# A two-layer graph network on one core: one barrier-free block ahead of the count pass, and edge sums with the one-hot matrix as weight

## The chip, the cores and the metric

The kernel runs on one core of a Trainium2 chip. The metric is the device time in microseconds (us), a median of three runs. The engines are TensorE (PE, its weight loads PEld), VectorE (DVE), ScalarE (ACT), GpSimd (POOL) and SyncE (SP), which here only issues DMA transfers.

## The reference

6250 nodes with 128 features, 200000 directed edges (src, dst) sorted by dst, 16 features an edge. One GCN network of two convolutions, then one GIN layer with edge messages; both outputs are added to x.

```python
h = relu(layernorm(x))                       # per node
# L0: twice: h @ W.T, sum over edges and self loops with dinv[src]*dinv[dst], + b,
#     graph-wide layernorm * g + be, relu;          x = x + result
# L1: h = relu(layernorm(x))
e = relu(bn(edge_attr @ ee_w1 + ee_b1)) @ ee_w2 + ee_b2
h = h + segment_sum(e, dst)
z = h + segment_sum(h[src], dst)
z = relu(bn(z @ mlp_w1 + b1)); z = relu(bn(z @ mlp_w2 + b2));   x = x + z
```

## The kernel before, in words

**Blocks.** The program is a row of blocks. Inside a block each engine runs its own list and waits only on named semaphores; all engines meet at the end of each block.

**Start.** A first block (L252) loads the constants, all parameters and the edge lists and computes from them, on one partition, the end of each tile of 128 or 256 edges; it also checks that dst is sorted (`falls`, `flags`). The second block (L360) spreads these rows over all partitions with K=1 matmuls (L393, copies L446), and finds by counting on VectorE (`count_tiles`, L451) the tile in which each window begins (`tile_of`, 50 counts of 782 cells), the tile of each wide step (7 of 782), of each narrow step (16 of 1563) and of each unit (4 of 1563). In the same block GpSimd subtracts a mean from 20 chunks of edge features (L572), TensorE sums them and their 16x16 products (`gram`, L409 and L414; a chunk's buffer is loaded again when its `gram` is done, four buffers), GpSimd gathers 50 tiles of dst (`get_tiles`, L565) into two buffers of ten, from which VectorE counts in-degrees (L511, L513), and x is centred by whole-array VectorE instructions (`center`, L200 to L204). At its end the edge weights of the batch norm are made (L523 to L552). The third block (L609 to L680) gathers 7 wide and 16 narrow blocks of 128 step rows (L617), turns them on TensorE (L663) and copies them out on ScalarE. Then x is scaled (L209), written to a table in DRAM (L760) and turned (L769, L777).

**Count pass** (L890 to L1032): one-hot matrices of bf16 made by VectorE (L1027, L1031) are multiplied by TensorE (L1012) into counts per (window of 16 nodes, source) which ScalarE takes out.

**Dense passes** (`dense_pass`, three of them, 136 chunks each). A chunk is 6 or 7 source slices: ScalarE turns counts into fp32r (L1184 in pass 0, L1187 in passes 1 and 2), TensorE multiplies them as moving operand of 368 columns with the high and low part of the node table as weights (`add_chunk`, L1264, 12.25 matmuls a chunk on average). Passes 0 and 1 carry an edge group of four steps with most chunks, 118 in pass 0 and 102 in pass 1. The group's work: `feature_products` (L1274), ScalarE's relu over 128x1024 cells (L1176), VectorE's one-hot of dst against 64 node numbers (`make_onehot`, L1200), `sum_messages` (L1286: the message is the weight, the one-hot of 64 columns moves, fp32, two matmul records for each product), and `add_sums` on VectorE (L1214: four adds of 128x64 from PSUM into `acc_edge`, one waiting for the other). A window of EWIN = 64 nodes gives 98 windows and 782 + 97 steps, 220 groups. The order of one TensorE turn is add_chunk(n), sum_messages(n-1), feature_products(n); a ring of three chunk buffers lies between ScalarE and TensorE.

**Between the passes** (`gcn_nodes`, `add_edges`, `start_layer`): product with the layer's matrix, norms, table write, transposes. In the end `gin_mlp` and `finish`.

Of the kernel before, what the change touches and what calls it, by code (L numbers as in the profile page):

```python
# [25 lines left out]
EWIN = 64  # L26
# [57 lines left out]
ROWS = ("L0_gnn_b1", "L0_gnn_g1", "L0_gnn_be1", "L0_gnn_b2", "L0_gnn_g2", "L0_gnn_be2",  # L84
        "L1_gnn_ee_b1", "L1_gnn_ee_g1", "L1_gnn_ee_bb1", "L1_gnn_ee_b2")
# [11 lines left out]
def program(nc, A, out):  # L97
    whole = ExitStack()
    with whole:
# [47 lines left out]
        rows = sb("rows", [P, len(ROWS), DIM])  # L147
        cols = sb("cols", [P, len(COLPARS)])
        mats = sb("mats", [P, len(MATS), DIM])
        ew1 = sb("ew1", [EDIM, DIM])  # L150
# [4 lines left out]
        wcol_row = sb("wcol_row", [1, SLOTS], I32)  # L155
        tile_row = sb("tile_row", [1, SLOTS], I32)
        dst_steps = sb("dst_steps", [P, SLOTS, 2], BF16)
        zeros_bf = sb("zeros_bf", [P, 512], BF16)
# [3 lines left out]
        def rowpar(name, parts=WINDOW):  # L162
            return rows[0:parts, ROWS.index(name), :]

# [57 lines left out]
        first = ExitStack()  # L222
        step_row = sb("step_row", [1, BSLOTS // (2 * BATCH) * ROWLEN], I32, first)
# [9 lines left out]
        node_id = sb("node_id", [WINDOW, WINDOWS], F32, prelude)  # L233
        lookup = sb("lookup", [WINDOW, WINDOWS + 1], F32, prelude)
# [5 lines left out]
        dst_all = acc[0:WINDOW, 0:HROWS].bitcast(I32)  # L240
        dst_next = acc[0:WINDOW, HROWS:2 * HROWS].bitcast(I32)
        falls = acc[0:WINDOW, 2 * HROWS:3 * HROWS]
        node_cells = nodes[:].rearrange("p w d -> p (w d)")
        src_all, upper = node_cells[:, 0:HROWS].bitcast(I32), node_cells[:, HROWS:2 * HROWS]
        one_row = spare[0:1].rearrange("p w d -> p (w d)")
        last_dst, end_wide = (one_row[:, k * TILES:(k + 1) * TILES] for k in range(2))
        end_narrow, tile_iota = (one_row[:, 3 * TILES + k * NTILES:3 * TILES + (k + 1) * NTILES] for k in range(2))
        last_int, end_int = (acc_edge[0:1, k * TILES:(k + 1) * TILES].bitcast(I32) for k in range(2))
        last_narrow = acc_edge[0:1, 2 * TILES:2 * TILES + NTILES]
        narrow_int = acc_edge[0:1, 2 * TILES + NTILES:2 * TILES + 2 * NTILES].bitcast(I32)  # L250
        s_const, s_par, s_x, s_dst, s_falls, s_falls_all = sems("const", "par", "x", "dst", "falls", "falls_all")
        with nc.Block() as block:  # L252
            @block.sync
            def _(sp):
                sp.dma_start(last_int, A["dst_last"]).then_inc(s_const, 16)
                sp.dma_start(tile_iota, A["tile_iota"]).then_inc(s_const, 16)
                sp.dma_start(narrow_int, A["dst_last_narrow"]).then_inc(s_const, 16)
                sp.dma_start(dst_all, A["dst"].rearrange("(p c) -> p c", p=WINDOW)).then_inc(s_dst, 16)
                sp.dma_start(dst_next, A["dst_next"].rearrange("(p c) -> p c", p=WINDOW)).then_inc(s_dst, 16)
                sp.dma_start(src_all, A["src"].rearrange("(p c) -> p c", p=WINDOW)).then_inc(s_dst, 16)  # L260
                for n, t in (("ident", ident), ("node_iota", node_iota), ("step_iota", step_iota),
                             ("node_id", node_id), ("next_node", next_node), ("general_shift", general_shift)):
                    sp.dma_start(t[:], A[n]).then_inc(s_par, 16)
                for k, n in enumerate(ROWS):
                    sp.dma_start(rows[:, k, :], A[n].unsqueeze(0).broadcast_to([P, DIM])).then_inc(s_par, 16)
                for k, n in enumerate(MATS):
                    sp.dma_start(mats[:, k, :], A[n]).then_inc(s_par, 16)
                sp.dma_start(ew1[:], A["L1_gnn_ee_w1"]).then_inc(s_par, 16)
                for k, n in enumerate(COLPARS):
                    sp.dma_start(cols[:, k:k + 1], A[n].unsqueeze(1)).then_inc(s_par, 16)  # L270
                sp.wait_ge(s_par, 16 * (6 + len(ROWS) + len(MATS) + 1 + len(COLPARS)))
# [317 lines left out]
        def arena_part(at, shape):  # L589
            size = 1  # L590
            for n in shape:
                size *= n
# [989 lines left out]
```

## Time and profile before

| | |
|---|---|
| median of three runs | 3020.91 us (3020.25 to 3021.78) |
| the profiled execution: device time, span | 3023.17 us, 3021.4 us |
| start, up to the count pass | 0 to 389 us |
| count pass | 389 to 1131 us |
| dense pass 0 with edge groups | 1135 to 1754 us |
| dense pass 1 with edge groups | 1842 to 2418 us |
| last table write, dense pass 2 without groups, MLP, finish | 2562 us to the end |
| busy over the span | PE 69%, DVE 50%, ACT 50%, POOL 6% |

Shares over the whole span are means over stages with different limits; a stage has to be read by itself. A matmul's duration contains its drain, so the pace of TensorE is read from start to start. Where the name of a tile says acc, it can be one of the temporary rows that share its memory.

### The profile page before, as it was taken

How to read it: one execution, taken by the hardware profiler on the slowest of the kernel's cores; microseconds unless marked ns; L12 is line 12 of the kernel's file. 1: busy time of each engine (PE TensorE's matmuls, PEld its weight loads, DVE VectorE, ACT ScalarE, POOL GpSimd, SP SyncE). 2: the span in 40 equal slices, each digit the busy share in tenths (PEclk: the TensorE clock that was granted, in tenths of full speed). 3: DMA queues.
4: the chain of work that ended last, by engine and by line, in shares of the span. 5: the costliest groups of instructions: out<-in, count | busy, mean ns of one | idle time of the engine just before them, and what ended most of it. 6: DMA issues, size and time to landing. Idle time of an engine off the chain costs nothing. (4 is left out here: it accounts for less than half of the span.)

```text
span 3021.4 us, 49343 instructions
## 1 busy us (share of the span) xinstructions
PE 2090.9 (69%) x15249; PEld 1822.6 (60%) x15251; DVE 1507.1 (50%) x4011; ACT 1501.1 (50%) x1737; POOL 172.1 (6%) x98
## 2 busy tenths in 40 slices
PE   3841245555555556999999943999999922499961
PEld 1420133333333336999999943999999912499941
DVE  5974589999999982333333251333333056100001
ACT  0000101234566665666666723666666900599970
POOL 1584100000000000000000000000000010000000
PEclk9975589999999997999999976999999966799985
DMA  3321100011112224222222204222222220443303
GB/s 111 128 82 54 53 7 22 35 46 49 65 71 79 80 84 146 78 78 78 78 78 79 73 3 149 78 78 78 78 78 78 95 69 23 172 157 134 148 1 85
DMA packets 134266, 238.54 MB, mean 79 GB/s; under 512 B 24287, under 2 KB 109894, under 8 KB 127555
## 3 DMA queue, kind: packets, MB, share of 16 engines
q1 hardware_dynamic: 126580, 226.69, 21.5%
q0 software_dynamic: 7504, 9.47, 1.1%
q8 instruction: 108, 1.77, 0.2%
q14 instruction: 74, 0.61, 0.1%
HBM read 179.94 MB, written 56.06 MB: 78 GB/s over the span
## 5 line engine op out<-in xcount | busy, mean ns | idle before, releaser
L1264 PE MATMUL bank<-ring,parts 128*128 128x368 f32 x4998 | 909.3, 337 | 95.1 <-ACT ring L1187 75.3
L1264 PEld LDWEIGHTS bank<-ring,parts 128*128 128x128 f32 x4998 | 838.3, 190 | 124.6 <-issue 98.3
L1012 PE MATMUL bank<-hot_key,hot_low 128*128 128x400 bf16 x1968 | 405.0, 352 | 335.2 <-DVE hot_key L1031 285.4
L1031 DVE TENSOR_SCALAR hot_key<-key_iota,key_steps,worth_steps 128x400 bf16<-128x400 bf16 x1968 | 599.5, 379 | 0.0
L1187 ACT ACTIVATE ring<-raw 128x2208 fp32r<-128x2208 uint8 (+1 forms) x272 | 556.5, 2080 | 12.6 <-DMA raw<-counts 9.5
L1012 PEld LDWEIGHTS bank<-hot_key,hot_low 128*128 128x128 bf16 x1968 | 275.4, 145 | 465.3 <-issue 437.1
L1286 PEld LDWEIGHTS bank<-onehot,edge_msg 128*128 128x128 f32 x3520 | 427.0, 193 | 8.2 <-ACT edge_msg L1176 8.2
L1200 DVE TENSOR_TENSOR onehot<-node_iota,dst_steps 128x512 f32<-128x512 f32 x220 | 152.3, 692 | 555.0 <-PE bank L1286 554.9
L1286 PE MATMUL bank<-onehot,edge_msg 128*128 128x64 f32 x3520 | 421.2, 273 | 7.6 <-ACT edge_msg L1176 7.6
L1176 ACT ACTIVATE edge_msg<-bank 128x1024 f32<-128x1024 f32 x220 | 225.8, 1026 | 369.2 <-PE bank L1274 369.2
L960 ACT ACTIVATE staged<-bank 128x400 uint16<-128x400 f32 x391 | 196.2, 502 | 427.1 <-PE bank L1012 417.5
L1184 ACT ACTIVATE ring<-raw 128x2208 fp32r<-128x2208 uint8 (+1 forms) x136 | 282.3, 2076 | 6.6 <-DMA raw<-counts 5.7
L1214 DVE TENSOR_TENSOR acc<-acc,bank 128x64 f32 x880 | 192.9, 219 | 111.6 <-PE bank L1286 12.7
L962 ACT ACTIVATE bank<-empty 128x400 f32<-128x400 bf16 x391 | 197.7, 506 | 0.0
L1194 DVE TENSOR_TENSOR acc<-acc,bank 128x368 f32<-128x368 f32 x51 | 27.3, 535 | 340.1 <-PE bank L1264 339.9
L1027 DVE TENSOR_TENSOR hot_low<-low_iota,low_steps 128x1024 bf16<-128x1024 bf16 x246 | 168.8, 686 | 13.5 <-PE bank L1012 9.2
L1274 PE MATMUL bank<-edge_w,attr_ring 17*128 17x128 f32 x3520 | 161.9, 298 | 16.6 <-DMA attr_ring<-in_attr_tiles 16.6
L1274 PEld LDWEIGHTS bank<-edge_w,attr_ring 17*128 17x128 f32 x3520 | 119.6, 187 | 32.5 <-DMA attr_ring<-in_attr_tiles 17.9
L1400 POOL TENSOR_TENSOR edge_bias<-rows,indeg 125x6400 f32<-125x6400 f32 x1 | 10.9, 10885 | 2089.8 <-POOLq L113 2089.8
L196 ACT ACTIVATE stat<-stat 125x50 f32<-125x50 f32 x2 | 0.5, 244 | 233.9 <-DVE stat L188 233.9
L1228 DVE TENSOR_TENSOR parts<-table_sb,parts 128x768 fp32r<-128x768 f32 (+1 forms) x24 | 23.4, 975 | 127.9 <-ACT parts L1169 127.9
L1421 PE MATMUL bank<-mats,acc 128*125 128x128 f32 x100 | 16.9, 344 | 92.4 <-PEq L1339 88.5
(215 smaller groups left out, 1129.3 us busy)
## 6 DMA issues: line engine op xcount, KB each, us to landing
raw<-counts SPq DMA_DIRECT2D x51, 2300.0 KB, 8.4
counts<-staged SPq DMA_DIRECT2D x97, 400.0 KB
attr_ring<-in_attr_tiles SPq DMA_DIRECT2D x880, 16.0 KB, 1.7
feat<-in_edge_attr SPq DMA_DIRECT2D x20, 625.0 KB
table<-nodes SPq DMA_DIRECT2D x3, 3125.0 KB
table_sb<-table SPq DMA_DIRECT2D x18, 384.0 KB, 3.5
nodes<-in_x SPq DMA_DIRECT2D x1, 3125.0 KB
x_rows<-in_x SPq DMA_DIRECT2D x1, 3125.0 KB
```

What stands on the lines that cost most here:

```text
L960: nc.scalar.activation(staged[:, half, k], unit_banks(n), ACT.Copy).then_inc(s_staged, 1)
L962: nc.scalar.activation(unit_banks(n + UNITRING - 1), empty[:], ACT.Copy).then_inc(s_clear, 1)
L1012: last = nc.tensor.matmul(flat_banks[:, bass.ds(at, BLOCK)], hot_low[:, h, :, k], hot_key[:, h, k, :], start=False, stop=False, skip_group ...
L1027: v.tensor_tensor(hot_low[:, h], low_iota[:], low_steps[:, bass.ds(first_step, BATCH)].unsqueeze(1) .broadcast_to([P, P, BATCH]), ALU.is_e ...
L1031: last = v.tensor_scalar(hot_key[:, h, k, :], key_iota[:], key_steps[:, bass.ds(i * (2 * BATCH) + (h * BATCH + k), 1)], worth_steps[:, bas ...
L1176: nc.scalar.activation(edge_msg[:].rearrange("p r c d -> p r (c d)"), banks[:, 2:6, 0:2 * DIM], ACT.Relu).then_inc(s_msg, 1)
L1184: nc.scalar.activation(to, src, ACT.Copy, accum_out=found[:, n:n + 1])\
L1187: nc.scalar.activation(to, src, ACT.Copy).then_inc(s_acts, 1)
L1214: v.tensor_tensor(part, part, bank[6 + e % 2][:, r * EWIN:(r + 1) * EWIN], ALU.add).then_inc(s_adds, 1)
L1264: last = nc.tensor.matmul(bank[g % 2][:, 0:GCOLS], parts[:, at + s, part, :], ring[:, n % CRING, s, :], start=(k == s == part == 0), stop= ...
L1274: last = nc.tensor.matmul(banks[:, 2 + r, c * DIM:(c + 1) * DIM], attr_ring[rows_here, e % 2, c * P:(c + 1) * P], edge_w4[rows_here, :], s ...
L1286: last = nc.tensor.matmul(bank[6 + e % 2][:, r * EWIN:(r + 1) * EWIN], edge_msg[:, r, c, :], onehot[:, e % 2, 2 * r + c, :], start=(c == 0 ...
```

## The change

1. **One block** takes the place of the first three. Parameters are loaded late in it. Spreading and counting begin with the narrow rows. The 50 counts for `tile_of` go to ScalarE as Sign activations over 782 cells with the accumulated sum. The centrings of the first ten feature chunks are shared by GpSimd (even) and VectorE (odd), the last ten are all VectorE's. The queue of SyncE loads features 4 to 9, then x, then parameters, then features 10 to 13, then (behind `s_wrow`) the step rows, then features 14 to 19. TensorE's order is: spread, gram 0 to 9, the check of falls, the 23 step-row blocks (narrow first, four buffers), gram 10 to 19, degrees, edge weights. VectorE's: counts, odd centrings, falls, step-row blocks, x sums, centrings 10 to 19, degree tiles, edge weights. GpSimd gathers step rows and the first 20 degree tiles alternately.
2. **x without whole-array instructions:** its square sums are 50 Square activations, its scaling 50 Relu activations with bias and scale; the table is written in five parts, each when its ten windows are done; VectorE copies the transposed quads and clears `acc_edge`.
3. **Edge sums:** EWIN is 128 (49 windows, 782 + 48 steps, 208 groups). The one-hot (fp32r, 128 columns) is the weight; the message moves as high and low fp32r part, 256 columns, one matmul for each product, 8 a group. The relu is two activations over 128x512; VectorE makes the low parts (two instructions over 128x512 from PSUM), a one-hot of 1024 cells, and joins the halves (a copy and an add over 512). GpSimd does the four adds of 128x128 into `acc_edge`, from two buffers of joined sums. TensorE's next sums wait for the join (banks 6 and 7 are now used whole by each group). Pass 0 carries 92 groups, pass 1 carries 116.
4. **turn_edges**, a new block ahead of `add_edges`: `acc_edge` is turned by 49 transposes and 13 copies. The rows of parameters of `gcn_nodes` are loaded at the head of each, the rows of window columns and tiles at the head of dense passes 0 and 1.

```diff
-EWIN = 64
+EWIN = 128
-                for w in range(WINDOWS):
-                    count_tiles(last_all, WINDOW, node_id[:, w:w + 1], tile_of[:, w:w + 1])
+            def _(act):
+                act.wait_ge(s_below, 1)
+                for w in range(WINDOWS):
...
+                    nc.scalar.activation(spare_cells[:, at:at + TILES], last_all[0:WINDOW], ACT.Sign, scale=-1.0,
+                                         bias=below[:, w:w + 1], accum_out=signs[:, w:w + 1]).then_inc(s_sign, 1)
...
+                for n in range(1, EARLY, 2):
+                    center_features(n)
+                dve.wait_ge(s_dst, 48)
...
-                center(dve, nodes[:], spare[:], x_sums, x_rstd)
+                dve.wait_ge(s_x, 16)
+                link(dve, v.tensor_reduce(x_sums, nodes[:], AX.X, ALU.add))
+                v.tensor_scalar(x_sums, x_sums, -1.0 / DIM, None, ALU.mult).then_inc(s_xmean, 1)
+                for n in range(EARLY, FCHUNKS):
+                    center_features(n)
...
-                relu_times(dve, nodes[:], x_rstd)
+                v.tensor_tensor(x_sums, x_sums, x_rstd, ALU.mult).then_inc(s_scale, 1)
+                v.memset(acc_edge, 0.0)
...
-                                nc.scalar.activation(edge_msg[:].rearrange("p r c d -> p r (c d)"),
-                                                     banks[:, 2:6, 0:2 * DIM], ACT.Relu).then_inc(s_msg, 1)
+                                for h in range(2):
+                                    nc.scalar.activation(message(0, h), products(h), ACT.Relu).then_inc(s_msg, 1)
...
-                    def add_sums(e):
...
-                            v.tensor_tensor(part, part, bank[6 + e % 2][:, r * EWIN:(r + 1) * EWIN],
-                                            ALU.add).then_inc(s_adds, 1)
+                    def join_sums(e):
+                        if e >= 2:
+                            dve.wait_ge(s_adds, (e - 1) * GROUP)
+                        dve.wait_ge(s_sums, e + 1)
+                        v.tensor_copy(tile_sums[:, e % 2], summed[:, :, 1, :]).then_inc(s_low_sums, 1)
+                        dve.wait_ge(s_low_sums, e + 1)
+                        v.tensor_tensor(tile_sums[:, e % 2], tile_sums[:, e % 2], summed[:, :, 0, :],
+                                        ALU.add).then_inc(s_joined, 1)
+                    def low_parts(e):
+                        for h in range(2):
+                            dve.wait_ge(s_msg, 2 * e + h + 1)
+                            v.scalar_tensor_tensor(message(1, h), products(h), 0.0, message(0, h), ALU.max,
+                                                   ALU.subtract).then_inc(s_rest, 1)
...
+                            if 0 <= n - 3 < EDGE_GROUPS:
+                                low_parts(n - 3)
                             if 0 <= n - 2 < EDGE_GROUPS:
                                 make_onehot(n - 2)
-                            if 0 <= n - 4 < EDGE_GROUPS:
-                                add_sums(n - 4)
+                            if 0 <= n - 3 < EDGE_GROUPS:
+                                join_sums(n - 3)
...
+                            for e in range(EDGE_GROUPS):
+                                pool.reg_load(col_regs, wcol_row[0:1, e * GROUP:(e + 1) * GROUP])
+                                pool.wait_ge(s_joined, e + 1)
+                                for r in range(GROUP):
+                                    col_at = pool.snap(col_regs[r], min_val=0, max_val=(EWINS - 1) * EWIN)
+                                    part = acc_edge[:, bass.ds(col_at, EWIN)]
+                                    if e or r:
+                                        pool.wait_ge(s_adds, e * GROUP + r)
+                                    nc.gpsimd.tensor_tensor(part, part, tile_sums[:, e % 2, r, :], ALU.add).then_inc(s_adds, 1)
...
-                        pe.wait_ge(s_msg, e + 1)
                         pe.wait_ge(s_hot, e + 1)
-                        if e >= 2:
-                            pe.wait_ge(s_adds, (e - 1) * GROUP)
+                        pe.wait_ge(s_rest, 2 * e + 2)
+                        if e >= 1:
+                            pe.wait_ge(s_joined, e)
...
-                                last = nc.tensor.matmul(bank[6 + e % 2][:, r * EWIN:(r + 1) * EWIN],
-                                                        edge_msg[:, r, c, :], onehot[:, e % 2, 2 * r + c, :],
+                                last = nc.tensor.matmul(summed[:, r], onehot[:, e % 2, 2 * r + c, :], edge_msg[:, r, c],
                                                         start=(c == 0), stop=(c == 1))
...
+        def turn_edges():
...
-        FIRST_PART = CHUNKS_ALL - 18
+        FIRST_PART = 92
```

## Rows read from the trace of the kernel before

**Rows 1.** Busy time by stretch: engines with counts, granted clock, DMA share, GB/s
```profile
389.00:1131.00 742.00, 405.01 (x1968) 275.41 (x1968) 727.82 (x2214) 340.53 (x783) 0.00 (x0) 0.97 0.14 54
1190.00:1710.00 520.00, 518.26 (x4954) 497.02 (x4953) 172.82 (x575) 344.95 (x337) 0.00 (x0) 1.00 0.23 79
1720.00:1750.00 30.00, 30.00 (x182) 30.00 (x181) 1.56 (x4) 28.91 (x28) 0.00 (x0) 1.00 0.01 2
```
**Rows 2.** Timeline of PE in pass 0: start us, us, what, count
```profile
1300.17 2.28 PE L1264 MATMUL bank<-ring,parts 128*128 128x368 f32 x12
1302.29 1.89 PE L1286 MATMUL bank<-onehot,edge_msg 128*128 128x64 f32 x16
1304.11 0.73 PE L1274 MATMUL bank<-edge_w,attr_ring 17*128 17x128 f32 x16
1304.77 2.27 PE L1264 MATMUL bank<-ring,parts 128*128 128x368 f32 x12
```
**Rows 3.** Timeline of DVE in pass 0, the same turn
```profile
1304.22 0.69 DVE L1200 TENSOR_TENSOR onehot<-node_iota,dst_steps 128x512 f32<-128x512 f32 x1 [2.68 <-PE bank L1286]
1304.83 1.31 DVE L1214 TENSOR_TENSOR acc<-acc,bank 128x64 f32 x4
```
**Rows 4.** Groups by form, DVE from 1131 us: busy us, mean ns, idle before
```profile
L1228 DVE TENSOR_TENSOR parts<-table_sb,parts 128x768 fp32r<-128x768 f32 x21 | 20.1, 959 | 83.7 <-ACT parts L1169 83.7
L1431 DVE TENSOR_TENSOR nodes<-nodes,bank 125x512 f32<-125x512 f32 x12 | 8.2, 687 | 6.2 <-PE bank L1421 6.1
```
**Rows 5.** Groups by form up to 460 us
```profile
L451 DVE TENSOR_SCALAR_CACHE_REDUCE acc<-acc,node_id 125x782 f32<-125x782 f32 x50 | 51.4, 1027 | 1.8
L451 DVE TENSOR_SCALAR_CACHE_REDUCE acc<-acc,step_iota 128x1563 f32<-128x1563 f32 x16 | 29.5, 1842 | 0.5
L777 ACT ACTIVATE acc<-bank 128x500 f32<-128x500 f32 x12 | 7.0, 587 | 10.7 <-PE bank L769 10.1
L446 DVE COPY acc<-bank 128x512 f32<-128x512 f32 x8 | 5.5, 692 | 15.6 <-PE bank L393 15.6
```
**Rows 6.** Timeline of POOL up to 440 us
```profile
0.28 0.10 POOL L1575 MEMSET const-float32-1.0<- 128x1 f32 x1
...
67.06 11.46 POOL L572 TENSOR_TENSOR feat<-feat,pilot 125x1280 f32<-125x1280 f32 x4 [66.60 <-DVE pilot L464]
...
167.97 7.63 POOL L565 DMA_INDIRECT acc<-in_dst_tiles,tile_of_int  x1 [0.30 <-issue]
...
293.69 0.95 POOL L617 DMA_INDIRECT acc<-in_pair_tiles,narrow_idx  x1 [2.35 <-DVE acc L654]
```
**Rows 7.** Timeline in the second gcn_nodes, POOL's one whole-array instruction
```profile
2420.66 10.88 POOL L1400 TENSOR_TENSOR edge_bias<-rows,indeg 125x6400 f32<-125x6400 f32 x1 [2089.77 <-POOLq L113]
```
**Rows 8.** Timeline of DVE, 150 to 200 us
```profile
167.69 6.83 DVE L202 TENSOR_TENSOR nodes<-nodes,stat 125x6400 f32<-125x6400 f32 x1
```
**Rows 9.** Timeline of DVE up to 240 us, the last instruction of the first block's rows
```profile
10.40 0.06 DVE L290 MEMSET spare<- 1x1 f32 x1
```
**Rows 10.** Timeline of PE up to 240 us
```profile
34.71 10.92 PE L393 MATMUL bank<-spare,ones 1*128 1x512 f32 x16 [5.87 <-PEq L252]
...
78.22 2.50 PE L414 MATMUL bank<-feat 125*128 125x128 f32 x20
...
82.90 2.50 PE L414 MATMUL bank<-feat 125*128 125x128 f32 x20
```
**Rows 11.** Timeline of DVE, 200 to 262 us
```profile
206.34 2.82 DVE L513 TENSOR_REDUCE lookup<-acc 125x10 f32<-125x2560 f32 x1
...
259.46 2.82 DVE L513 TENSOR_REDUCE lookup<-acc 125x10 f32<-125x2560 f32 x1
```
**Rows 12.** Timeline of all engines, 336 to 412 us
```profile
343.25 0.19 DVE L791 TENSOR_SCALAR dinv<-indeg 125x50 f32<-125x50 f32 x1 [3.56 <-PEq L701]
...
352.03 0.31 SPq L760 DMA_DIRECT2D table<-nodes  x1
...
384.12 0.23 DVE L924 MEMSET empty<- 128x200 uint32 x1 [25.39 <-PEq L113]
...
389.44 0.69 DVE L1027 TENSOR_TENSOR hot_low<-low_iota,low_steps 128x1024 bf16<-128x1024 bf16 x1 [4.27 <-PEq L997]
```

More of the change, by code:

```diff
@@ L247, in program @@
[L247 to L251, printed above, removed]
+        plan = ExitStack()
@@ new lines, in program @@
+        s_const, s_ids, s_par, s_x, s_dst, s_ints, s_rows, s_falls, s_falls_all = sems(
+            "const", "ids", "par", "x", "dst", "ints", "rows", "falls", "falls_all")
+        s_gram, s_gmat, s_gval, s_mask, s_sign, s_below, s_xmean, s_square = sems(
+            "gram", "gmat", "gval", "mask", "sign", "below", "xmean", "xsquare")
+        s_all, s_spread, s_tiles, s_degused, s_shift, s_deg, s_wt, s_wturn, s_wrow, s_back = sems(
+            "all", "spread", "tiles", "degused", "shift", "deg", "wt", "wturn", "wrow", "back")
@@ new lines, in program @@
+        s_idx_ready, s_ident = sems("idx_ready", "ident")
+        s_degrows = [sem(f"s_degrows{k}") for k in range(DEGBUFS)]
+        s_got = [sem(f"s_got{k}") for k in range(RB)]
+        s_made, s_rowturn, s_rowcopy = sems("made", "rowturn", "rowcopy")
+        blocks = [("narrow", j) for j in range(CB)] + [("wide", j) for j in range(WB)]
+        spread = [(row, table, k, min(512, size - k)) for row, table, size in (
+            (end_narrow, narrow_all, NTILES), (last_dst, last_all, TILES), (end_wide, wide_all, TILES),
+            (last_narrow, window_all, NTILES)) for k in range(0, size, 512)]
@@ L300, in _ @@
-                v.tensor_scalar(halves[:, 0:1], bank[0][0:1, 1:2], -1.0, float(EDGES), ALU.mult, ALU.add)
-            @block.tensor
-            def _(pe):
-                pe.wait_ge(s_falls, 1)
-                nc.tensor.matmul(bank[0][0:1, 0:2], ones[0:WINDOW, 0:1], col[0:WINDOW, 0:2], start=True,
-                                 stop=True).then_inc(s_falls_all, 1)
-        last_all, wide_all = (acc[:, k * TILES:(k + 1) * TILES] for k in range(2))
-        everywhere = acc2[:].rearrange("p a n -> p (a n)")
@@ L351, in program @@
-        s_feat = [sem(f"s_feat{k}") for k in range(FBUFS)]
-        s_cent, s_gram, s_gmat, s_gval, s_mask = sems("cent", "gram", "gmat", "gval", "mask")
-        s_all, s_spread, s_tiles, s_degused, s_shift, s_deg, s_wt, s_wturn, s_wrow, s_back = sems(
-            "all", "spread", "tiles", "degused", "shift", "deg", "wt", "wturn", "wrow", "back")
-        s_idx_ready = sem("s_idx_ready")
-        s_degrows = [sem(f"s_degrows{k}") for k in range(DEGBUFS)]
-        spread = [(row, table, k, min(512, size - k)) for row, table, size in (
-            (last_dst, last_all, TILES), (end_wide, wide_all, TILES), (end_narrow, narrow_all, NTILES),
-            (last_narrow, window_all, NTILES)) for k in range(0, size, 512)]
@@ L1521, in program @@
             edge_bias = sb(f"edge_bias{layer}", [WINDOW, WINDOWS, DIM], F32, tail)
[L1522 removed]
+            node_rows = sb(f"node_rows{layer}", [WINDOW, 4, DIM], F32, tail)
+            gcn_nodes(layer, nodes, spare, x_rows, edge_bias, node_rows)
             if layer == 1:
+                turn_edges()
                 add_edges(nodes, edge_bias)
```

689 lines of the change are left out of this document (390 added, 299 removed).

## The prediction

> **What bounds the kernel now.** I read first the busy time by stretch, since shares over the whole span mix stages [rows 1]. The count pass is VectorE's: busy 727.8 of 742 us; nothing in the change touches it. In a dense pass with edge groups TensorE is busy 518 of 520 us and its clock is granted in full; its 4954 matmul records at 12.25 + 32 a chunk are 112 chunks, 4.63 us each (ScalarE's 337 records, three a chunk, say the same). Without edge groups ScalarE's conversions are back to back (28.9 of 30 us) and the 182 matmuls make 14.9 chunks, about 2.04 us each. So a group costs what it puts on top of a chunk: 4.63 - 2.04 = 2.59 us, on TensorE. The timeline of one turn shows the parts, start to start: add_chunk 2.12, sum_messages 1.82 (16 records, 0.114 each), feature_products 0.66 us [rows 2]. VectorE in that turn does 0.69 + 1.31 us and idles 2.7 [rows 3]. Before the count pass no engine is full; there waits and block ends set the time.
>
> **Part 3, edge sums, on TensorE.** A matmul of 368 columns goes out every 0.177 us with its first weight load counted; near 0.163 within the row. Per column that is 0.43 ns and some 10 ns beside. The new sum is 8 matmuls of 256 columns: 0.117 us each, 0.94 in all, if the load of 128 weight columns hides behind the one before, as it does in L1264. The fp32 loads of L1286 pass in 0.114 us together with 64 columns, which allows it too. Other bound: load and columns in series, 0.114 + 0.107 each, 1.8 us: no gain. I take 0.94, since L1264 is the same kind of weight. TensorE's turn: 2.16 (12.25 matmuls) + 0.94 + 0.66 = 3.76 us. The Trainium skill, TensorE: Matmul & The Clock Gate, section LDWEIGHTS, puts a load of 128 columns at about 107 ns; by it the load just fits under 256 columns, the sum is the same.
>
> **On VectorE.** From the rows: TT over 768 cells from SBUF 0.959, over 512 from SBUF 0.69, so 1024 cells cost about 1.22 us; with one input in PSUM 512 cells cost 0.687 [rows 3, 4]; a copy of 512 from PSUM 0.692 [rows 5]. Instructions that don't wait for each other start about 0.08 us before the last one's end (L1214 after L1200 [rows 3]). The turn is: low parts 2 x 0.61, one-hot 1.15, join copy 0.61, its add (it waits for the copy) 0.05 + 0.61, add_group an eighth of about 0.5: 3.7 us. This was 2.0: VectorE goes from idle to as full as TensorE, and the two now wait in a ring: second low part -> sums -> join -> next low parts. Its length: 0.61 + 0.68 (low parts), 0.05 + 0.94 + 0.17 (wait, sums, drain), 0.69 + 0.05 + 0.61 (join) = 3.80 us; the one-hot lies under the sums, with 0.01 us to spare. ScalarE: the two relus at 0.59 each (500 cells: 0.587 [rows 5]) and a conversion of 2.04 make 3.2 us, covered.
>
> **On GpSimd.** The new adds of 128x128, four in a chain, have no like in the trace. Bounds: 1280 cells take 11.46 / 4 = 2.87 us, 2.24 ns a cell [rows 6]; 6400 cells take 10.88 us, 1.70 ns a cell [rows 7]. Low: 0.22 us. High: the line through both has a fixed 0.86 us, so 1.06 us. The memset of one cell at 0.10 us [rows 6] speaks for a small fixed part; I take 0.29 + 0.10, and 0.11 for wait and register address, as L1214 shows (1.31 / 4 less its 0.219), so 0.50 us an add and 2.0 a group. To this comes the port: L565, a gather's issue, began at 167.97 and took 7.63 us, while VectorE's instruction with two SBUF inputs ran from 167.69 for 6.83 [rows 6, 8]: GpSimd stands still for such an instruction, VectorE doesn't. The one-hot is one, so 1.22 us a turn, and an estimated 0.3 for reading four registers: 3.5 us. That is only just below the ring. By the GPSIMD Engine Reference of the Trainium skill (section Performance versus the Vector engine) a two-input op costs about 2.6 cycles a cell and VectorE should keep such work; 128 cells come to an estimated 0.28 us. The trace's 2.24 ns agrees, and the sum stays the same. Its section Specifications has the port shared with instructions of two SBUF inputs, as the 7.63 us show.
>
> Three engines within 0.3 us of each other, with a ring of waits, won't mesh perfectly: I take T = 4.0 us a chunk with group. Bounds: 3.76 (TensorE alone) and GpSimd's high end (4 x 1.17 + 1.5 = 6.2). Sum: before 220 x 4.63 + 52 x 2.04 = 1125 us; after 208 x 4.0 + 64 x 2.04 = 963 us. **-162 us.** Only -31 of it is the smaller number of groups (12 x 2.59).
>
> **Parts 1 and 2, up to the count pass.** By VectorE's and TensorE's order: rows ready at 10.5 us as before [rows 9]; 24 K=1 matmuls, 16.4 us at the pace of the first 16 [rows 10], now start there and not at 34.7: 27. Pilot mean 5: 32. Counts 16 x 1.88, 7 x 1.07, 4 x 1.88 with small ones [rows 5]: 80. ScalarE's 50 Signs (782 cells, by the conversions' 2.04 us for 2208 cells below 1 us each) end before that, so the 50 x 1.07 = 53 us of L451 leave the path. But gram 1 needs VectorE's first centring, which stands behind the counts, so gram 0 to 9 fall at 82 to 126, at 4.68 each [rows 10] and some 2 us cold. The falls check waits for them, and the step rows (16 x 3.30 [rows 6], the wide ones behind shared gathers 11) for that: 191. Indices, x sums: 201. Gram 10 to 19 again 4.68 each, last centring 242 (feature 19 can only be loaded after gram 15). Then degrees: from the end of the second buffer to that of the fifth is 53.1 us [rows 11], paced by gathers that wait for the buffers; two buffers more make 65: 307. Edge weights 10, block end 4: dinv at 322, where it is 343 now [rows 12]. So 24 us ahead of the broadcast, 53 of counting and three of x's four whole-array instructions (6.83 each [rows 8]) leave the path, 98 us; but half the grams now stand behind the counts, half behind the step rows and the degrees behind these, and 77 come back. Then the table: it was written for 32.1 us from 352.03 on, all after the scaling. Now the first fifth goes about 4 us after dinv and the rest follows while ScalarE scales; the write stays 32, the count starts 5.3 later: 363.5 instead of 389.4. **-26 us** (bounds -10 to -42: 16 us either way for gathers and feature loads on queues whose order is new). No edit touches a queue during the count pass.
>
> **Part 4 and edges.** turn_edges: 13 copies at about 0.61 and a block's ends of about 3: **+11.** Parameter rows at the head of the two gcn_nodes: VectorE's first instruction waits for four transfers, some 4 us after the block's start instead of 2, partly caught up: **+3.** At the head of dense passes 0 and 1 two row loads come first (+1 each), but features 2 to 7 no longer stand behind all table loads: **-6** together.
>
> **Sum.** -162 - 26 + 11 + 3 - 6 = -180. The profiled execution has 3021.4 us of span and 3023.17 of device time, the median is 3020.91: I take the span's scale. 3021 - 180 = 2841, say **2842 us.**
>
> **The rivals.**
> - *GpSimd is somewhat slower and sets the pace* (adds of 0.65 to 0.8 with their gaps): T = 4.1 to 4.7, say 4.4, 2842 + 208 x 0.4 = 2925 us. For: it is 0.3 us below the ring, and the fixed cost is unknown. Against: two buffers of joined sums. 0.20.
> - *GpSimd's adds cost 0.84 us or more*: T passes 4.87 (180 / 208 over 4.0), and the kernel is slower. At the high end T = 6.2, 3299 us. For: the line through the two rows; against: the 0.10 us memset and 2.24 ns a cell. 0.07.
> - *The sums don't get cheaper*, weight load not hidden: 1.8 us, the ring 4.66, 2979 us. Against: L1264. 0.06.
> - *All meshes and the start gains more*: T = 3.77, -48, and -15 more: 2779 us. 0.10.
> - Forecast, T 3.85 to 4.15: 2811 to 2873 with its own spread of the start to 2795 and 2889: 0.57.
>
> **How the numbers follow.** The range 2765 to 2960 holds the forecast, the fast case and nine tenths of the first rival, with 2 in 10 left out above all on the slow side. About 0.2% is what a measurement of this kernel tells from no change. Faster 0.91 (all but the second rival and the top of the third), same 0.01, slower 0.08.
>
> **What would show it.** L1286's successor at 8 records of 256 columns, 0.117 us start to start; the turn of TensorE at 4.0 with 0.2 us of idle before the sums; VectorE above 90% in dense passes 0 and 1; POOL TENSOR_TENSOR of 128x128 near 0.4 us, four starting about 0.5 apart except under the one-hot; the last conversion of pass 0 some 45 to 110 us earlier relative to its start; the count's first one-hot near 364; VectorE idle between about 85 and 120 and around each pair of degree tiles. Wrong if GpSimd's four adds fill the turn (wait of join_sums for s_adds), if the relus come late, or if the start ends after 389.

## The result and the profile after

2980.37 us, median of three runs (2975.46 to 2987.58): 0.9868 of the kernel before, 95% interval 0.9835 to 0.9901. That is 40 us less where 180 were forecast; the time lies above the range. The profiled execution has a span of 2985.8 us, 35.6 less than before.

Stages of the kernel after, which answer to [rows 1]; the second row is the head of dense pass 0, from the conversion of chunk 0 to that of chunk 7, the third the 84 turns behind it, the last the turn without groups:

```profile
373.00:1115.00 742.00, 406.16 (x1968) 276.47 (x1968) 727.55 (x2214) 340.69 (x783) 0.00 (x0) 0.97 0.14 54
1129.00:1194.00 65.00, 35.21 (x186) 31.34 (x186) 22.59 (x29) 24.90 (x31) 7.29 (x16) 0.63 0.26 82
1194.10:1563.40 369.30, 350.20 (x3041) 310.88 (x3042) 327.33 (x432) 264.66 (x338) 211.89 (x332) 0.96 0.25 87
1640.00:1670.00 30.00, 26.75 (x164) 26.45 (x163) 1.57 (x5) 23.01 (x24) 0.00 (x0) 1.00 0.01 1
```

Behind the head a turn takes 369.3 / 84 = 4.40 us, not 4.0, and no engine is full. Yet most single turns are what was forecast. An undisturbed one, TensorE and VectorE (with [rows 2] and [rows 3]):

```profile
1300.97 1.19 PE L1383 MATMUL bank<-edge_msg,onehot 128*128 128x256 f32 x8
1302.09 0.73 PE L1371 MATMUL bank<-edge_w,attr_ring 17*128 17x128 f32 x16
1302.74 2.29 PE L1361 MATMUL bank<-ring,parts 128*128 128x368 f32 x12
1304.98 1.19 PE L1383 MATMUL bank<-edge_msg,onehot 128*128 128x256 f32 x8
```
```profile
1299.59 1.28 DVE L1293 SCALAR_TENSOR_TENSOR edge_msg<-bank,edge_msg 128x512 fp32r<-128x512 f32 x2
1300.79 1.32 DVE L1276 TENSOR_TENSOR onehot<-node_iota,dst_steps 128x1024 fp32r<-128x1024 f32 x1
1302.26 0.69 DVE L1285 COPY tile_sums<-bank 128x512 f32<-128x512 f32 x1 [0.15 <-PE bank L1383]
1302.99 0.69 DVE L1287 TENSOR_TENSOR tile_sums<-tile_sums,bank 128x512 f32<-128x512 f32 x1
1303.60 1.28 DVE L1293 SCALAR_TENSOR_TENSOR edge_msg<-bank,edge_msg 128x512 fp32r<-128x512 f32 x2
```

Start to start 4.01 us. Of each eight turns five are of this kind; one takes 4.45 (VectorE's L1270, 0.53 us, stands between the join and the next low parts), and two together cost some 2.3 us more than the same two turns where nothing waits for features (attr3_late, below). What they meet is seen on SyncE's queue and on TensorE at one of the 2.3 MB loads of counts:

```profile
1404.83 0.35 SPq L1197 DMA_DIRECT2D raw<-counts  x1
1406.21 33.74 SPq L1210 DMA_DIRECT2D attr_ring<-in_attr_tiles  x32
```
```profile
1411.80 1.19 PE L1383 MATMUL bank<-edge_msg,onehot 128*128 128x256 f32 x8
1414.70 1.17 PE L1371 MATMUL bank<-edge_w,attr_ring 17*128 17x128 f32 x16 [1.71 <-DMA attr_ring<-in_attr_tiles]
1415.79 3.71 PE L1361 MATMUL bank<-ring,parts 128*128 128x368 f32 x14
```

The products (L1371) wait 1.71 us for edge features and then run at the lower clock (1.2 GHz) for a while: 1.17 us instead of 0.73, and 3.71 for 14 matmuls that take 2.60 elsewhere. The granted clock from 1414.7 to 1419.3 is 0.63, a mean of both levels, and 1.00 (2.4 GHz) from 1389 to 1405. Not every wait has this sequel. Behind the one of 0.82 us at 1277.45 the clock stays at 1.00 (first row; the second is the stretch above):

```profile
1277.40:1282.00 4.60, 4.55 (x50) 4.29 (x54) 3.36 (x6) 3.11 (x4) 2.81 (x5) 1.00 0.06 14
1414.70:1419.30 4.60, 4.60 (x30) 4.38 (x31) 2.42 (x3) 3.11 (x4) 1.82 (x4) 0.63 0.06 14
```

Of the 24 waits for features in the two passes, 11 were followed by such a stretch; the other 13, three of them of 1.9 to 2.2 us, were not. How long a feature load takes, by its issues from 1385 to 1404 and from 1404 to 1415 us (KB each, median us to landing):

```profile
attr_ring<-in_attr_tiles SPq DMA_DIRECT2D x20, 16.0 KB, 1.7
```
```profile
raw<-counts SPq DMA_DIRECT2D x1, 2300.0 KB
attr_ring<-in_attr_tiles SPq DMA_DIRECT2D x8, 16.0 KB, 6.2
```

In the head of the pass, 65.2 us against 44.7 before, SyncE's queue and the other engines take turns (the queue, then all engines):

```profile
1149.11 1.90 SPq L1210 DMA_DIRECT2D attr_ring<-in_attr_tiles  x4
1151.06 0.41 SPq L1190 DMA_DIRECT2D table_sb<-table  x1
1161.37 1.83 SPq L1210 DMA_DIRECT2D attr_ring<-in_attr_tiles  x4
1163.25 0.42 SPq L1190 DMA_DIRECT2D table_sb<-table  x1
```
```profile
1154.49 0.84 ACT L1245 ACTIVATE parts<-table_sb 128x768 fp32r<-128x768 f32 x1 [8.46 <-DMA table_sb<-table]
1155.36 0.96 DVE L1306 TENSOR_TENSOR parts<-table_sb,parts 128x768 fp32r<-128x768 f32 x1 [6.50 <-ACT parts L1245]
1156.24 1.28 DVE L1293 SCALAR_TENSOR_TENSOR edge_msg<-bank,edge_msg 128x512 fp32r<-128x512 f32 x2
1157.62 2.05 PE L1383 MATMUL bank<-edge_msg,onehot 128*128 128x256 f32 x8 [5.26 <-issue]
1159.60 1.24 PE L1371 MATMUL bank<-edge_w,attr_ring 17*128 17x128 f32 x16
```

Products at 1147.35 let the feature load out at 1149.11; the next table piece stands behind it (1151.06), lands at 1154.5, and only when it is split does VectorE come to the low parts, TensorE to the sums and to the next products at 1159.60: 12.25 us for one chunk.

Start and count: VectorE's first one-hot of the count is at 373.28 us, 16.2 earlier than in [rows 12]. Two stations of it, gram 1 and the last of the early grams on TensorE:

```profile
81.11 4.42 PE L586 MATMUL bank<-feat,ones 125*1 125x320 f32 x8 [39.71 <-DVE feat L414]
...
123.58 2.50 PE L591 MATMUL bank<-feat 125*128 125x128 f32 x20
```

### The profile page after: what moved, and what is told of

The parts are those of the page before. It is cut to its first block and busy times, and to the rows that moved or that the text cites. A ratio compares the mean times of both kernels' runs of the same rounds, so it can differ in the third digit from the quotient of the medians.

```text
span 2985.8 us, 46428 instructions
## 1 busy us (share of the span) xinstructions
PE 1981.6 (66%) x13251; PEld 1655.5 (55%) x13252; DVE 1923.3 (64%) x3878; ACT 1586.7 (53%) x2184; POOL 636.3 (21%) x915
## 5 line engine op out<-in xcount | busy, mean ns | idle before, releaser
L1361 PE MATMUL bank<-ring,parts 128*128 128x368 f32 x4998 | 930.5, 343 | 96.3 <-ACT ring L1263 77.2
L1361 PEld LDWEIGHTS bank<-ring,parts 128*128 128x128 f32 x4998 | 861.9, 195 | 125.5 <-issue 102.0
L1347 POOL TENSOR_TENSOR acc<-acc,tile_sums 128x128 f32 x832 | 521.3, 627 | 1504.4 <-DVE tile_sums L1287 1391.9
L1253 ACT ACTIVATE edge_msg<-bank 128x512 fp32r<-128x512 f32 x416 | 226.1, 596 | 258.2 <-PE bank L1371 258.2
L1383 PE MATMUL bank<-edge_msg,onehot 128*128 128x256 f32 x1664 | 257.1, 299 | 67.0 <-issue 53.5
L1293 DVE SCALAR_TENSOR_TENSOR edge_msg<-bank,edge_msg 128x512 fp32r<-128x512 f32 x416 | 266.8, 683 | 35.5 <-ACT edge_msg L1253 35.5
L1383 PEld LDWEIGHTS bank<-edge_msg,onehot 128*128 128x128 f32 x1664 | 224.6, 199 | 111.6 <-issue 111.6
L1276 DVE TENSOR_TENSOR onehot<-node_iota,dst_steps 128x1024 fp32r<-128x1024 f32 x208 | 276.3, 1328 | 0.0
L1270 DVE TENSOR_TENSOR acc<-acc,bank 128x368 f32<-128x368 f32 x51 | 27.2, 534 | 363.5 <-PE bank L1361 363.5
L1285 DVE COPY tile_sums<-bank 128x512 f32<-128x512 f32 x208 | 143.9, 692 | 69.8 <-PE bank L1383 64.3
L1371 PE MATMUL bank<-edge_w,attr_ring 17*128 17x128 f32 x3328 | 158.7, 307 | 34.7 <-DMA attr_ring<-in_attr_tiles 34.7
L1371 PEld LDWEIGHTS bank<-edge_w,attr_ring 17*128 17x128 f32 x3328 | 117.5, 194 | 65.4 <-DMA attr_ring<-in_attr_tiles 39.6
L1287 DVE TENSOR_TENSOR tile_sums<-tile_sums,bank 128x512 f32<-128x512 f32 x208 | 143.0, 687 | 7.1
```

Of the source, the lines that this page charges most:

```text
L1253: nc.scalar.activation(message(0, h), products(h), ACT.Relu).then_inc(s_msg, 1)
L1276: v.tensor_tensor(onehot[:, e % 2], node_iota[:, 0:EWIN].unsqueeze(1).broadcast_to([P, 2 * GROUP, EWIN]), dst_steps[:, at:at + GROUP, :].r ...
L1293: v.scalar_tensor_tensor(message(1, h), products(h), 0.0, message(0, h), ALU.max, ALU.subtract).then_inc(s_rest, 1)
L1347: nc.gpsimd.tensor_tensor(part, part, tile_sums[:, e % 2, r, :], ALU.add).then_inc(s_adds, 1)
L1361: last = nc.tensor.matmul(bank[g % 2][:, 0:GCOLS], parts[:, at + s, part, :], ring[:, n % CRING, s, :], start=(k == s == part == 0), stop= ...
L1371: last = nc.tensor.matmul(banks[:, 2 + r, c * DIM:(c + 1) * DIM], attr_ring[rows_here, e % 2, c * P:(c + 1) * P], edge_w4[rows_here, :], s ...
```

## The experiments

Twelve kernels, each against the kernel before on its own chip; the ratio compares with that kernel there, so between rows it is safer than the medians. Head: from the conversion of chunk 0 to that of chunk 7, passes 0 and 1. Turn: mean of the others with group. Waits: TensorE's for attr_ring, in all. Count: start of its first one-hot.

| kernel | head, us | turn, us | waits, us (times) | count | median, us | ratio, 95% interval |
|---|---|---|---|---|---|---|
| before | 44.7, 44.3 | 4.65, 4.65 | 16.6 (9) | 389.4 | | 1 |
| after | 65.2, 64.4 | 4.40, 4.43 | 34.7 (24) | 373.3 | 2980.4 | 0.9868 (0.9835 to 0.9901) |
| tables_ahead | 64.6, 64.8 | 4.28, 4.33 | 30.0 (23) | 369.9 | 2968.2 | 0.9855 (0.983 to 0.9879) |
| ahead2 | 37.3, 36.8 | 4.33, 4.36 | 33.2 (24) | 370.5 | 2915.9 | 0.9649 (0.9617 to 0.9681) |
| attr3 | 37.9, 36.9 | 4.32, 4.30 | 32.8 (23) | 371.3 | 2914.3 | 0.9675 (0.9652 to 0.9697) |
| attr3_late | 38.0, 37.6 | 4.09, 4.09 | none | 371.3 | 2870.0 | 0.951 (0.9494 to 0.9526) |
| raw_on_scalar | 64.3, 64.2 | 4.51, 4.46 | 48.5 (24) | 371.1 | 2995.5 | 0.9932 (0.9916 to 0.9949) |
| no_adds | 64.4, 64.2 | 4.30, 4.34 | 36.0 (24) | 371.7 | 2963.8 | 0.9821 (0.9801 to 0.984) |
| hot_twice | 37.8, 38.1 | 4.09, 4.09 | none | 372.0 | 2869.2 | 0.9506 (0.9488 to 0.9523) |
| gp_centre | 64.9, 64.7 | 4.29, 4.33 | 30.8 (23) | 333.4 | 2933.2 | 0.9731 (0.9715 to 0.9747) |
| best1 | 34.8, 36.0 | 4.09, 4.09 | none | 332.9 | 2827.5 | 0.9371 (0.9356 to 0.9387) |
| rows_first | 36.2, 34.6 | 4.09, 4.09 | none | 329.4 | 2820.6 | 0.9345 (0.933 to 0.9359) |
| best2 | 36.1, 34.8 | 4.09, 4.09 | none | 303.5 | 2796.0 | 0.9263 (0.925 to 0.9275) |
| best3 | 36.1, 35.1 | 4.09, 4.09 | none | 304.8 | 2797.2 | 0.9263 (0.9251 to 0.9276) |

**The head: tables_ahead and ahead2.**

> Only the order of SyncE's queue at the head of dense passes 0 and 1 differs from the changed kernel: the load of table piece k+2 is issued before features k+1, so one piece ahead. Theory H (the head is a loop of one chunk: products k-2, feature load k, table load k+1, its high and low part, relu, low parts, sums, products k-1): the loop then covers two chunks, and the first seven conversion-to-conversion steps of a pass, 65.2 and 64.4 us in the changed kernel, fall to 35 to 45 us each; 40 to 55 us less in all, near 2932 us. Rival (the low clock or the transfers themselves set the head): 60 us or more stay, 2970 to 2980 us. The turns behind the head stay at 4.4 us on average under both.

The edit was mistaken: the loop that was written gave the old order, so this kernel says nothing on the head. It is a repeat of the changed kernel, and shows how far the long turns vary (4.28 and 4.40).

> The order named for tables_ahead, which that kernel did not have (there the queue's order came out as in the changed kernel, so it was a repeat of it: 0.9855). Here table piece k+2 stands directly behind features k, two pieces ahead of where it stood. Theory H (in the head the loop is products k-2, features k, table k+1, high and low part, relu, low parts, sums, products k-1): it now covers two chunks, the first seven steps take 35 to 45 us and not 65, in both passes, and the ratio to the kernel before is 0.968 to 0.973. Rival (clock and transfers set it): over 60 us, ratio 0.985.

```diff
...
+                            for later in {1: (2, 3)}.get(k, (k + 2,) if 2 <= k < NP - 2 else ()):
+                                next_table(later)
```

The head falls to 37 us in both passes, the turns stay, the ratio falls by 0.02, to just under the expected 0.968 to 0.973. SyncE's queue in that head, and the head's row by stretch (clock 0.73 where it was 0.63):

```profile
1144.39 1.83 SPq L1210 DMA_DIRECT2D attr_ring<-in_attr_tiles  x4
1146.28 0.42 SPq L1190 DMA_DIRECT2D table_sb<-table  x1
1150.74 1.83 SPq L1210 DMA_DIRECT2D attr_ring<-in_attr_tiles  x4
```
```profile
1126.30:1163.60 37.30, 27.19 (x178) 24.55 (x179) 22.77 (x30) 25.12 (x32) 9.76 (x13) 0.73 0.42 137
```

Feature loads now follow each other in 6.35 us, half of 12.26: theory H. The clock is not what sets the head: it is still low (0.73) where the head is 28 us shorter.

**The long turns: attr3, raw_on_scalar, attr3_late.**

> Three buffers for edge features instead of two (the two rows of step numbers now share one tile, on partitions 0 and 32, to make the room). Theory C (every eighth turn is long because the feature load that is under way during a 2.3 MB load of counts lands after 6 us and not 1.7, and TensorE's clock falls in the wait): the waits for attr_ring disappear, turns behind the head go from 4.40 and 4.42 to 4.05 to 4.15 us, 50 to 65 us less; the head's loop, where theory H holds, covers two chunks, 35 to 50 us less. Together 2870 to 2895 us. Rival (these turns are long for TensorE's clock or for VectorE's add of the accumulated bank, and the feature load is only what the wait is put down to): turns stay at 4.3 to 4.4, and what is gained is the head's, 2935 to 2945 us.

```diff
-                attr_ring = sb(f"attr_ring{layer}", [P, 2, SUPER], F32, tail)
+                attr_ring = sb(f"attr_ring{layer}", [P, ABUFS, SUPER], F32, tail)
...
-                        if e >= 2:
-                            sp.wait_ge(s_prod, e - 1)
+                        if e >= ABUFS:
+                            sp.wait_ge(s_prod, e - ABUFS + 1)
```

Half a miss. The head fell by 55 us in the two passes together (35 to 50 expected), but the waits stayed, 32.8 us, and with them the turns. From the last issue of a feature load to its products there were 5.24 us in the changed kernel (6.40 before); the third buffer makes it 9.25, except for the load behind a load of counts. There it is 6.2 to 8.0 us in all cases but one (9.35), with the wait counted in, and 4.7 to 6.0 without it, hardly more than with two buffers (the 6.4 us of the next expectation contains the wait). There SyncE had already stood at the wait for the conversions, since the third buffer lets it run ahead. That made the queue a suspect beside the transfer.

> The loads of counts behind the first two are issued by ScalarE's queue and not by SyncE's, at about the same time. Theory C (the transfer itself delays the features): nothing changes, the turns stay at 4.40 us, within 10 us of the changed kernel. Rival Q (SyncE's queue stands at the wait for the conversions, and the next feature load is issued late for that): the long turns go, 50 to 65 us less, 2915 to 2930 us.

```diff
-                            if n % NP == NP - 2 and n // NP + 2 < GROUPS:
-                                load_raw(n // NP + 2)
...
+                            if k == 0 and 1 <= g < GROUPS - 1:
+                                act.wait_ge(s_acts, g * NP)
+                                nc.scalar.dma_start(raw[:, (g + 1) % 2],
+                                                    counts[:, (g + 1) * GWIN * BLOCK:(g + 2) * GWIN * BLOCK])\
+                                    .then_inc(s_raw[(g + 1) % 2], 16)
```

```profile
1406.41 0.33 ACTq L1254 DMA_DIRECT2D raw<-counts  x1
```
```profile
1412.51 1.19 PE L1386 MATMUL bank<-edge_msg,onehot 128*128 128x256 f32 x8
1415.70 1.24 PE L1374 MATMUL bank<-edge_w,attr_ring 17*128 17x128 f32 x16 [2.00 <-DMA attr_ring<-in_attr_tiles]
1416.87 4.66 PE L1364 MATMUL bank<-ring,parts 128*128 128x368 f32 x14
```

With two buffers the queue is not it: the load of counts goes out on ScalarE's, the features land after 7.0 us all the same, the products still wait, and the turn gets longer (4.51). So the kernel is not within 10 us of the changed one, as theory C had it, but some 19 us slower (0.0064 of the ratio). The Trainium skill, DMA: Bandwidth & Descriptors, section Issuing engines are not separate DMA queues, says that transfers of whichever engine interleave on the same 16 DMA engines. This trace agrees: another engine's queue did not bring the features home earlier.

The semaphore events of the traces, read for every load of features that stands behind a load of counts, say more. Counted from the issue of the load of counts, the features land 8.6 to 10.8 us later in the kernel before, the changed one, attr3, attr3_late and raw_on_scalar alike, whether their last issue stands 2 or 4 us behind it, and the load of counts itself lands after 7.9 to 10.1 us. (Loads at the change from pass 0 to pass 1 are left out.) So the features come home about when the bulk load is through. That is why raw_on_scalar, which issues them sooner behind it, waits longer.

> Three feature buffers as in attr3, and each load of counts stands three feature loads later in SyncE's queue, where the conversions that it waits for are done. In attr3 the feature load behind a load of counts had 6.4 us from its last issue to its products and the others 9.25, and the products still waited. Theory C+Q (both matter: the transfer under a load of counts takes about 6 us, and the queue's stand at the conversions takes the third buffer's lead away): the waits for attr_ring go, turns behind the head are 4.05 to 4.15 us, 35 to 55 us below attr3, 2860 to 2880 us, ratio 0.949 to 0.955. Rival (the long turns are not the features'): turns 4.3, ratio 0.967 as attr3.

```diff
-                            if n % NP == NP - 2 and n // NP + 2 < GROUPS:
-                                load_raw(n // NP + 2)
+                            if n % NP == 1 and 2 <= n // NP + 1 < GROUPS:
+                                load_raw(n // NP + 1)
```

As expected, in full. No wait for attr_ring is left; the 84 turns of pass 0 behind the head take 343.6 us (4.09 each) at a clock of 1.00:

```profile
1162.00:1505.60 343.60, 339.62 (x3049) 301.29 (x3048) 326.78 (x432) 264.39 (x337) 218.19 (x335) 1.00 0.26 93
```

So both hold: the transfer makes the load late, and with the third buffer the queue's stand decides whether the buffer helps. The loads behind a load of counts still land 4.9 to 7.2 us after their last issue in attr3_late, but now there are 9.4 us and more until their products.

**What sets the 4.01 us: no_adds and hot_twice.**

> The changed kernel with GpSimd's four adds of joined sums to acc_edge left out, and the waits for them; the edge messages are so missing from the sums. Theory V (in an undisturbed turn VectorE is full: 3.97 us of work in 4.01): the undisturbed turn goes to 3.90, only by the one-hot's 1.32 us coming back to 1.22. Rival G (GpSimd's adds pace the turn): 3.8 or less. Under both the head, 65 us, and the long turns stay; the run is 10 to 25 us below the changed kernel, ratio 0.979 to 0.984.

> attr3_late with the one-hot made only for the first two groups of a pass (later groups reuse them, so the sums go to wrong cells); this takes 1.32 of VectorE's 3.97 us off a turn. Theory V (VectorE is what fills the undisturbed turn, the ring of waits and TensorE lie just below): the turn falls from 4.01 only to 3.75 to 3.85, the ring's 3.80 or TensorE's 3.76 of the prediction, with VectorE idle for 1 us of it. If neither the ring nor TensorE were so near, it would fall to 3.2, ScalarE's. The run: 2835 to 2850 us, ratio 0.938 to 0.945.

```diff
                     def make_onehot(e):
                         if e >= 2:
-                            dve.wait_ge(s_sums, e - 1)
+                            return
```

Without GpSimd's adds the undisturbed turn is 3.94: they don't pace it. Without the one-hot it is 4.01 still, where 3.75 to 3.85 was expected, and the run (2869.2 us) equals attr3_late and not the 2835 to 2850 of theory V. VectorE and TensorE in hot_twice:

```profile
1271.03 0.69 DVE L1286 COPY tile_sums<-bank 128x512 f32<-128x512 f32 x1 [1.39 <-PE bank L1384]
1271.76 0.69 DVE L1288 TENSOR_TENSOR tile_sums<-tile_sums,bank 128x512 f32<-128x512 f32 x1
1272.36 1.28 DVE L1294 SCALAR_TENSOR_TENSOR edge_msg<-bank,edge_msg 128x512 fp32r<-128x512 f32 x2
1275.03 0.69 DVE L1286 COPY tile_sums<-bank 128x512 f32<-128x512 f32 x1 [1.39 <-PE bank L1384]
```
```profile
1271.51 2.29 PE L1362 MATMUL bank<-ring,parts 128*128 128x368 f32 x12
1273.74 1.18 PE L1384 MATMUL bank<-edge_msg,onehot 128*128 128x256 f32 x8
1274.85 0.73 PE L1372 MATMUL bank<-edge_w,attr_ring 17*128 17x128 f32 x16
```

VectorE idles 1.39 us and the turn doesn't move: theory V falls, the ring of waits sets it. Low parts to sums 1.38 (TensorE's sums start at 1273.74), sums to copy 1.29, copy to the next low parts 1.33: 4.00. The turn with L1270 is also 4.45 still, though VectorE has room: that instruction lies in the ring. In no_adds two of the three parts are the same and sums to copy is 1.22. That kernel leaves out one wait of VectorE ahead of the copy and all of GpSimd's work; the runs do not separate the two. The idle time ahead of the copy grew to 0.20 us, so the shorter one-hot, by which theory V forecast the fall, is not what gave it.

TensorE is close behind the ring. Its own work in such a turn is 1.11 + 0.66 us (sums, products) and, where nothing waited, 2.12 for twelve matmuls [rows 2]: an estimated 3.89 us. So a shorter ring alone would gain some 0.1 us a turn.

**The start: gp_centre, and what can be had beyond.**

> All of the first ten chunks of edge features are centred by GpSimd; in the changed kernel the odd ones stand on VectorE behind the counts. Theory S (gram 1 to 9 wait for nothing but that): gram 9 ends at 85 to 90 us instead of 126, the step rows and all that follows start 35 us earlier, the count's first one-hot is at 335 to 342 us and not 373, and the run gives 2941 to 2950 us. Rival (GpSimd is held up by VectorE's counts, or the feature loads pace the grams): gram 9 ends after 110 us, and under 15 us are gained.

```diff
-                for n in range(1, EARLY, 2):
-                    center_features(n)
                 dve.wait_ge(s_dst, 48)
...
-                for n in range(0, EARLY, 2):
+                for n in range(EARLY):
                     center_features(n)
```

```profile
41.39 2.31 PE L584 MATMUL bank<-feat,ones 125*1 125x320 f32 x8
...
81.02 2.50 PE L589 MATMUL bank<-feat 125*128 125x128 f32 x20
```

Gram 9 ends at 83.5 us instead of 126.1, and the count starts 40 us earlier, at 333.4: a little more than theory S said (335 to 342), and so is the run, 2933.2 us against 2941 to 2950.

> attr3_late, the order of ahead2 and the centring of gp_centre together. If the three causes are independent: start 29 us and more earlier than in the changed kernel, head of passes 0 and 1 at 33 to 38 us each, turns 4.05 to 4.15: attr3_late less 40 us, 2820 to 2845 us, ratio 0.935 to 0.943. If they hide one another (the shorter head is there in attr3 already): 2830 to 2850 us.

The start's 40 us come on top; of the head only 3.2 and 1.6 us more, as both edits cure the same loop. 2827.5 us.

> best1 with one more change of order on VectorE: the five degree tiles no longer stand behind all ten late centrings, but after the 4th (tiles 0 and 1), the 7th, the 9th and the 10th, so that GpSimd's gathers for tiles 2 to 4 (17 us each) go on while TensorE sums features. Theory D (in best1 the late grams and the degree gathers are two stretches one behind the other, 41 and 65 us, with neither bound by an engine): the last degree tile ends at 230 to 242 us and not 274, and the kernel is 30 to 42 us below best1: 2787 to 2797 us, ratio 0.923 to 0.928. Rival (the gathers slow down beside the feature loads and centrings): under 15 us.

```diff
+                        for k in {13: (0, 1), 16: (2,), 18: (3,), 19: (4,)}.get(n, ()):
+                            count_degrees(k)
```

The last degree tile, in best1 and in best2:

```profile
271.21 2.82 DVE L517 TENSOR_REDUCE lookup<-acc 125x10 f32<-125x2560 f32 x1
```
```profile
241.79 2.82 DVE L514 TENSOR_REDUCE lookup<-acc 125x10 f32<-125x2560 f32 x1
```

29.4 us earlier, and the kernel 31.5 us below best1. The tile ends at 244.6, just behind the bound that was set.

> best1 with GpSimd's order changed: all 23 gathers of step rows, then the first 20 degree tiles, instead of alternately. Theory R (a narrow block took 3.69 us in the changed kernel and 3.30 before because a degree gather is issued on GpSimd beside it, and VectorE's fourth-last instruction of the block waits 0.4 us for it): narrow blocks take 3.3 us, the step rows end 6 to 10 us earlier, and as the degree gathers still end before the late centrings, the run is 6 to 10 us below best1, 2817 to 2822 us. Rival (the gathers aren't what lengthens the blocks): 3.69 us stay and nothing is gained.

> best2 with the gathers of rows_first, and the second degree tile one centring later. Theory R (rows_first's count began 3.5 us earlier than best1's, since 16 narrow blocks take 3.29 and not 3.69 us and the wide ones give part of it back) holds here too, unless the degree gathers, now all behind the step rows, come late for the first tiles: 3 to 6 us below best2, 2790 to 2793 us. Rival (the gathers are late, and the tiles with them): the same as best2 or up to 10 us more.

In rows_first a narrow block takes 3.29 us (3.69 in best1), so the degree gathers' issues are what lengthens it. The step rows end 8.2 us earlier, but the count starts only 3.5 us earlier, since part of the gain is lost again behind them; the ratio is lower by 0.003. On top of best2 the same order gives nothing: there the count starts 1.3 us later than in best2, the ratio is the same, as the rival had it. best2 and best3 are the fastest versions, 7.4% under the kernel before and 6% under the changed one.

## Why the prediction was wrong

**The account.** 180 us forecast, 35.6 in the profiled execution; the 144 missing lie here:

| | forecast | measured | missing |
|---|---|---|---|
| up to the count's first one-hot | -26 | -16.2 | 10 |
| heads of passes 0 and 1 (7 steps each) | -15 | +40.6 | 55 |
| 192 further turns, against 4.0 us each | 0 | 33 + 46 | 79 |
| between the passes | +14 | +21 | 7 |

(The first seven steps were forecast as turns, 4.0 for 4.63, and 3 us less.) These are 151; of the 7 too many, 4 are that a turn before took 4.65 over a pass and not 4.63 (the prediction's own 112 chunks in 520 us give 4.64), and the rest that the twelve further turns without group cost 21 us and not 24.

**The step that failed most: the turn T = 4.0 us "a chunk with group", taken as the mean.** It is the length of the undisturbed turn, to 0.01 us, and that is in part luck: the ring was taken at 3.80 with 0.2 added because three engines would not mesh, while it is 4.00 by itself. As the mean it is wrong: 4.40 and 4.43. The prediction weighed the four engines and their ring; it never asked whether the feature load still fits into the shorter turn. Its lead, last issue to products, was 6.40 us before and became 5.24; during a load of counts it lands 5.2 to 7.1 us after its last issue in the kernel before and 5.7 to 7.5 in the changed one. Before, the lead was just enough most times: behind the heads seven waits are left, of 0.2 to 0.7 us. In the changed kernel every load of counts costs a wait, 24 in all, and 11 of them cost 1.0 to 2.6 us more through the lower clock. attr3_late takes 61 of the 79 us away ((4.40 - 4.09) x 84 + (4.43 - 4.09) x 108, unrounded); against tables_ahead, the repeat of the changed kernel with turns of 4.28 and 4.33, it is 42, so much do the long turns vary between runs. The other 18 are VectorE's L1270 and the chunks of 14 matmuls.

**The step with the wrong sign: "Heads of dense passes: -6".** It saw that features 2 to 7 no longer stand behind the table loads, not that the table loads now stand behind features that wait for products. ahead2 shows it by that order alone: -28 us in each pass, which would have made the heads 15 us shorter than before, as forecast.

**The start: -26 was -16, within its bounds.** Spread done 27.6 us (27), pilot 31.5 (32), counts 79.0 (80), early grams 126.0 (126), step rows 199.1 (191: blocks of 3.69 us with two gather issues each, not 3.30), last centring 248.8 (242), degrees 65.4 us behind it (65), dinv 328.9 (322), count 373.3 (363.5). The mechanism was right; the blocks and the late grams were sized too low. That the grams stand behind the counts was seen and priced, and gp_centre shows it to be worth 40 us.

**What held, and what did not in part.** The ring's parts were 1.34, 1.11 and 1.35 us in the forecast and are 1.38, 1.29 and 1.33, so the ring is 4.00 and not 3.80. The sums take 1.12 us a group and not 0.94, but not through their pace: within the row they start every 0.118 us, as forecast (0.117). The first step takes 0.19 and the last, to the products, 0.21. So the weight load hides, and 1.12 is far from the 1.8 of the other bound. (In add_chunk the pace within the row is 0.168 in the kernel before, where the prediction read 0.163.) GpSimd: 0.46 us an add, 0.64 start to start (0.39 and 0.50 forecast), 1.22 beside the one-hot, and covered. VectorE is held up too, against the prediction: its one-hot takes 1.32 us beside the adds and 1.21 in no_adds. turn_edges: 9.1 us (11). The parameter rows were sized too low: +6.8 and +3.5 us of wait, 3 together forecast.

**The rivals.** None of their mechanisms sets the turn. The first has a turn of 4.4 us, the measured mean, but by GpSimd: in no_adds, without GpSimd's adds, the mean turn is 4.30 and 4.34, as in tables_ahead with them. The third gives 2979 us, nearly the time measured, but by a turn of 4.66 through the sums; the turns show that the match is chance.

## What to carry to other kernels

When an engine's turn gets shorter, redo the lead of every transfer that is issued once a turn: its slack shrinks with the turn while its landing time under the heaviest transfer stays. For a queue that issues in order, write down the loop of waits in the filling phase by itself: two loads with different waits in one queue can chain two pipelines into one that takes every step in series. And one more buffer helps only if nothing else in its queue stands and waits.

## What the runs showed of the hardware

- A load of 16 KB lands after 1.7 us, and after 6.2 to 7.0 while 2.3 MB are under way, whether these were issued on the same queue or on another engine's. Counted from the issue of the 2.3 MB that is 8.6 to 10.8 us, about when they have landed themselves (7.9 to 10.1).
- A wait of 1.7 us in a TensorE that had been full was followed by 4.6 us with a granted clock of 0.63, a mean of both levels: it cost 1.1 us in 14 matmuls and 0.44 in the products. In the changed kernel such a stretch followed 11 of 24 waits for features; the other 13, three of 1.9 to 2.2 us among them, cost the wait alone.
- VectorE's instruction of 128x128 cells beside the issue of a gather on GpSimd took 0.61 us instead of 0.23, once a block; with one gather a block less it was gone (rows_first).
- Eight matmuls of 256 columns with changing weights of 128 columns start every 0.118 us within their row, and take 1.12 us from the first to what follows them.
- GpSimd's add of 128x128 cells takes 0.46 us, and the wait for the one before it on its own semaphore 0.18 more.
